# Two operand sums moved from VectorE to accumulating DMAs, and an eighth seven-product pair

## The diff under test

The S pairs were 4, 7, 10, 12, 14, 16 and 17; they are now 4, 6, 8, 10, 12, 14, 16 and 17: eight where there were seven. From the third of them (pair 8) on, VectorE no longer makes D1 and D3: B11 and B22 are loaded a second time, from HBM straight into one of three sums buffers, and two accumulating DMAs from GpSimd's queue add B12 to them. The columns of the sums are reordered so that SC, D1, SA, D3 are the first half, in three buffers, and SB, D2, SD, D4 the second, in one. The low part of the sums is made in two halves of 1280 columns, and in the pairs with the DMAs the low parts of the plain blocks come before the sums that need D1. A raw buffer of an S pair is loaded again after its sums as well as its low parts. The input of the first small layer shares the sums' space.

```diff
+SUM_SLOTS = 3
+FIRST_BY_DMA = 2
...
-KINDS = "PPPPSPPSPPSPSPSPSSPP"
+KINDS = "PPPPSPSPSPSPSPSPSSPP"
...
-SC, D1, SB, D2, SA, D3, SD, D4 = columns(P, 512, P, 512, P, 512, P, 512)
+SC, D1, SA, D3, SB, D2, SD, D4 = columns(P, 512, P, 512, P, 512, P, 512)
+SUMS_1, SUMS_2 = slice(SC.start, D3.stop), slice(SB.start, D4.stop)
...
+    def by_dma(p):
+        return KINDS[p] == "S" and strassen.index(p) >= FIRST_BY_DMA
...
+    blocks_at = {(p - 1 if KINDS[p - 1] == "P" else p): p for p in range(pairs) if by_dma(p)}
...
-        sums = sb("sums", [P, pair_width], F32)
+        half_width = pair_width // 2
+        all_sums = sb("sums", [P, (SUM_SLOTS + 1) * half_width], F32)
+        sums_1 = [all_sums[:, s * half_width:(s + 1) * half_width] for s in range(SUM_SLOTS)]
+        sums_2 = all_sums[:, SUM_SLOTS * half_width:(SUM_SLOTS + 1) * half_width]
...
             for p in range(RAW_SLOTS, pairs):
                 s = p % RAW_SLOTS
+                if p in blocks_at:
+                    q = blocks_at[p]
+                    k = strassen.index(q)
+                    if k >= SUM_SLOTS:
+                        sp.wait_ge(sums_lo, 2 * (k - SUM_SLOTS) + 1)
+                    b11_b22 = pair_dram[q, :, B11.start:B11.start + 2 * apart].rearrange("p (u v) -> p u v", u=2)
+                    d1_d3 = sums_1[k % SUM_SLOTS].rearrange("p (u v) -> p u v", u=2)
+                    sp.dma_start(d1_d3[:, :, D1], b11_b22[:, :, 0:batch]).then_inc(
+                        blocks_loaded[k % SUM_SLOTS], 16)
                 if p - RAW_SLOTS < EARLY:
                     sp.wait_ge(early_lo, 2 * ((p - RAW_SLOTS) * TC + 1))
                 elif KINDS[p - RAW_SLOTS] == "P":
                     sp.wait_ge(lo_ready, tiles_split(p - RAW_SLOTS, TC - 1))
                 else:
                     sp.wait_ge(plain_lo, 2 * strassen.index(p - RAW_SLOTS) + 2)
+                    sp.wait_ge(sums_made, 5 * strassen.index(p - RAW_SLOTS) + 6)
...
-                    act.wait_ge(sums_made, made + 3)
-                    act.activation(hi[summed][:, 0:D2.stop], sums[:, 0:D2.stop], ACT.Copy).then_inc(sums_hi, 1)
+                    if by_dma(p):
+                        act.wait_ge(d1_summed, 16 * n_by_dma(p))
+                        act.wait_ge(d3_summed, 16 * n_by_dma(p))
+                    act.wait_ge(sums_made, made + 2)
+                    act.activation(hi[summed][:, SUMS_1], sums_1[strassen.index(p) % SUM_SLOTS], ACT.Copy).then_inc(sums_hi, 1)
                     act.wait_ge(sums_made, made + 5)
-                    act.activation(hi[summed][:, D2.stop:D4.stop], sums[:, D2.stop:D4.stop], ACT.Copy).then_inc(sums_hi, 1)
+                    act.activation(hi[summed][:, SUMS_2], sums_2, ACT.Copy).then_inc(sums_hi, 1)
...
+                    sums_a = sums_1[k % SUM_SLOTS]
+                    by_half = sums_a.rearrange("p (u v) -> p u v", u=2)
+
+                    def low_parts():
+                        if slots_free_at[p]:
+                            dve.wait_ge(pairs_used, slots_free_at[p])
+                        dve.wait_ge(plain_hi, 2 * k + 2)
+                        if k:
+                            for cols in PLAIN:
+                                low_part(plain, r, cols, plain_lo)
+                        else:
+                            low_part(plain, r, PLAIN_1, plain_lo, 2)
+
                     if k:
-                        dve.wait_ge(sums_lo, k)
+                        dve.wait_ge(sums_lo, 2 * k)
...
                     dve.tensor_tensor(by_half[:, :, SC], x[:, A11.start:A21.stop].rearrange("p (u v) -> p u v", u=2),
-                                      by_tile[:, :, A21], ALU.subtract).then_inc(sums_made, 1)
-                    if k:
+                                      by_tile[:, :, A21], ALU.subtract).then_inc(sums_made, 2 if by_dma(p) else 1)
+                    if by_dma(p):
+                        low_parts()
+                        dve.wait_ge(d1_summed, 16 * n_by_dma(p))
+                    elif k:
                         dve.tensor_tensor(by_half[:, :, D1], b11_b22, b12_twice, ALU.add).then_inc(sums_made, 1)
...
                     dve.wait_ge(sums_made, made + 2)
-                    dve.tensor_tensor(sums[:, SB.start:D2.stop], sums[:, SC.start:D1.stop], x[:, A22.start:B22.stop],
+                    dve.tensor_tensor(sums_2[:, 0:P + batch], sums_a[:, SC.start:D1.stop], x[:, A22.start:B22.stop],
                                       ALU.add).then_inc(sums_made, 1)
                     dve.wait_ge(sums_made, made + 3)
-                    dve.tensor_tensor(sums[:, SD], x[:, A12], sums[:, SB], ALU.subtract).then_inc(sums_made, 1)
-                    dve.tensor_tensor(sums[:, D4], sums[:, D2], x[:, B21], ALU.add).then_inc(sums_made, 1)
-
-                    if slots_free_at[p]:
-                        dve.wait_ge(pairs_used, slots_free_at[p])
-                    dve.wait_ge(plain_hi, 2 * k + 2)
-                    if k:
-                        for cols in PLAIN:
-                            low_part(plain, r, cols, plain_lo)
-                    else:
-                        low_part(plain, r, PLAIN_1, plain_lo, 2)
+                    sb_, d2, sd, d4 = columns(P, batch, P, batch)
+                    dve.tensor_tensor(sums_2[:, sd], x[:, A12], sums_2[:, sb_], ALU.subtract).then_inc(sums_made, 1)
+                    dve.tensor_tensor(sums_2[:, d4], sums_2[:, d2], x[:, B21], ALU.add).then_inc(sums_made, 1)
+                    if not by_dma(p):
+                        low_parts()
+                    dve.wait_ge(sums_hi, 2 * k + 1)
+                    dve.tensor_tensor(lo[summed][:, SUMS_1], sums_a, hi[summed][:, SUMS_1].bitcast(F32),
+                                      ALU.subtract).then_inc(sums_lo, 1)
                     dve.wait_ge(sums_made, made + 5)
                     dve.wait_ge(sums_hi, 2 * k + 2)
-                    dve.tensor_tensor(lo[summed][:, :], sums[:, :], hi[summed][:, :].bitcast(F32),
+                    dve.tensor_tensor(lo[summed][:, SUMS_2], sums_2, hi[summed][:, SUMS_2].bitcast(F32),
                                       ALU.subtract).then_inc(sums_lo, 1)
...
+        @block.gpsimd
+        def _(pool):
+            for p in strassen:
+                if by_dma(p):
+                    b12 = pair_dram[p, :, B12]
+                    sums_a = sums_1[strassen.index(p) % SUM_SLOTS]
+                    pool.wait_ge(blocks_loaded[strassen.index(p) % SUM_SLOTS], 16 * ((n_by_dma(p) - 1) // SUM_SLOTS + 1))
+                    if n_by_dma(p) > 1:
+                        pool.wait_ge(d1_summed, 16 * (n_by_dma(p) - 1))
+                        pool.wait_ge(d3_summed, 16 * (n_by_dma(p) - 1))
+                    pool.dma_start(sums_a[:, D1], b12, accum_op=ALU.add).then_inc(d1_summed, 16)
+                    pool.dma_start(sums_a[:, D3], b12, accum_op=ALU.add).then_inc(d3_summed, 16)
...
                 pe.wait_ge(sums_hi, 2 * k + 2)
                 five(hi, hi, starts=first)
-                pe.wait_ge(sums_lo, k + 1)
+                pe.wait_ge(sums_lo, 2 * k + 2)
                 five(hi, lo)
                 end = five(lo, hi, stops=last)
```

More of the change, by code:

```diff
@@ L90, in build, with n_by_dma @@
     assert not slots_free_at[first_s]
+    def by_dma(p):
+        return KINDS[p] == "S" and strassen.index(p) >= FIRST_BY_DMA
+    def n_by_dma(p):
+        return strassen.index(p) - FIRST_BY_DMA + 1
+    blocks_at = {(p - 1 if KINDS[p - 1] == "P" else p): p for p in range(pairs) if by_dma(p)}
     def loads(p):
@@ L117, in build @@
         ones_block = nc.const_aps.tensor(1.0, [P, P], BF16)
-        x_act = sb("x_act", [P, 4, batch], F32)
         h1_act = sb("h1_act", [P, P], F32)
@@ L121, in build @@
         y = sb("y", [quarters, P], F32)
-        q1_copy, v_sum, u_sum, c21_part, c22_part = (sums[:, n * batch:(n + 1) * batch] for n in range(5))
+        q1_copy, v_sum, u_sum, c21_part, c22_part = (all_sums[:, n * batch:(n + 1) * batch] for n in range(5))
+        x_act = all_sums[:, 5 * batch:9 * batch].rearrange("p (b n) -> p b n", b=4)
         x_acc = [psum(f"x_acc{b}", [P, batch]) for b in range(4)]
@@ L150, in build @@
         sums_made = sem("sums_made")
+        blocks_loaded = [sem(f"blocks_loaded{n}") for n in range(SUM_SLOTS)]
+        d1_summed = sem("d1_summed")
+        d3_summed = sem("d3_summed")
         pairs_used = sem("pairs_used")
@@ L180, in _ @@
                 sp.dma_start(raw[p][:, at(t, ALL)], pair_dram[p, :, at(t, ALL)]).then_inc(tile_loaded[n - 1], 16)
+            apart = B22.start - B11.start
             for p in range(RAW_SLOTS, pairs):
                 s = p % RAW_SLOTS
+                if p in blocks_at:
[7 more added lines that the diff above has]
+                        blocks_loaded[k % SUM_SLOTS], 16)
                 if p - RAW_SLOTS < EARLY:
@@ L294, in _ @@
                     b12_twice = x[:, B12].rearrange("p (u v) -> p u v", u=1).broadcast_to([P, 2, batch])
+                    sums_a = sums_1[k % SUM_SLOTS]
```

(14 more changed lines are left out.)

## What the kernel has to compute

```python
out1 = white_features @ w_in.T + b_in        # [512, 5120] @ [5120, 256]
out2 = black_features @ w_in.T + b_in        # the same weights
x = clip(concatenate([out1, out2], axis=1), 0, 1)
x = clip(x @ w_h1.T + b_h1, 0, 1)            # 512 -> 32
x = clip(x @ w_h2.T + b_h2, 0, 1)            # 32 -> 32
return x @ w_out.T + b_out                   # 32 -> 1, all in fp32
```

## Where the time went without the edit

| | busy us | share of the span |
|---|---|---|
| TensorE matmul | 111.1 | 96% |
| VectorE | 103.8 | 90% |
| ScalarE | 63.3 | 55% |
| GpSimd | 0.2 | 0% |

### Its profile

One profiled execution on the slowest core, in us unless ns is written; L12 is line 12 of the kernel. 1 busy time (PEld: TensorE's weight loads), 2 busy tenths in 40 slices (PEclk: granted clock), 3 DMA queues, 4 the chain that ended last, 5 costly groups with the idle time before them and its releaser, 6 DMA issues.

```text
span 115.6 us, 1341 instructions
## 1 busy us (share of the span) xinstructions
PE 111.1 (96%) x531; PEld 90.5 (78%) x531; DVE 103.8 (90%) x103; ACT 63.3 (55%) x62; POOL 0.2 (0%) x4
## 2 busy tenths in 40 slices
PE   7899999999999999999999999999999999999981
PEld 7767888888888888888888888888888886886850
DVE  0549898999999999999999999999999999999942
ACT  4449873599923996069609931991390599200000
POOL 0000000000000000000000000000000000000000
PEclk9999999999999999999999999999999999999999
DMA  3999999999789595895948576675960000000000
GB/s 66 402 358 411 425 420 422 432 418 429 294 273 422 223 333 165 340 418 167 397 102 354 135 319 181 281 227 227 280 221 0 0 0 0 0 0 6 0 0 1
DMA packets 4342, 26.44 MB, mean 229 GB/s; under 512 B 748, under 2 KB 1008, under 8 KB 2416
## 3 DMA queue, kind: packets, MB, share of 16 engines
q1 hardware_dynamic: 4192, 26.22, 59.7%
q10 hardware_dynamic: 144, 0.13, 0.6%
HBM read 26.35 MB, written 0.00 MB: 228 GB/s over the span
## 4 chain that ended last, share of the span: by engine, by line
DVE 51%; DMA 20%; PE 14%; issue 9%; SPq 3%; ACT 1%; DVEq 0%
DVE lo L256 23%; DMA raw<-features 20%; DVE lo L328 11%; PE x_acc L374 10%; DVE sums L308 6%; DVE sums L312 4%; DVE sums L316 4%; SPq L180 3%; DVE sums L305 2%; PE q L413 1%; PE q L492 1%; ACT hi L210 1%; PE x_acc L413 1%; SPq L177 1%; PE q L514 0%
## 5 line engine op out<-in xcount | busy, mean ns | idle before, releaser
L256 DVE TENSOR_TENSOR lo<-raw,hi 128x2560 fp32r<-128x2560 f32 (+6 forms) x38 | 53.3, 1435 | 2.6 <-ACT hi L210 2.3
L210 ACT ACTIVATE hi<-raw 128x1280 fp32r<-128x1280 f32 (+5 forms) x45 | 43.8, 1033 | 7.1 <-DMA raw<-features 6.9
L374 PE MATMUL x_acc<-lo,hi 128*128 128x512 f32 x104 | 33.4, 390 | 0.0
L374 PE MATMUL x_acc<-hi 128*128 128x512 f32 (+1 forms) x106 | 29.8, 389 | 0.6 <-ACT hi L210 0.3
L374 PE MATMUL x_acc<-hi,lo 128*128 128x512 f32 x104 | 30.1, 390 | 0.0
L374 PEld LDWEIGHTS x_acc<-hi 128*128 128x128 f32 x106 | 19.5, 188 | 5.6 <-ACT hi L210 0.8
L246 ACT ACTIVATE hi<-sums 128x1280 fp32r<-128x1280 f32 x7 | 8.9, 1277 | 26.3 <-DVE sums L312 26.3
L374 PEld LDWEIGHTS x_acc<-lo,hi 128*128 128x128 f32 x104 | 19.4, 188 | 4.3 <-DVE lo L256 0.4
L374 PEld LDWEIGHTS x_acc<-hi,lo 128*128 128x128 f32 x104 | 19.5, 188 | 4.0
L328 DVE TENSOR_TENSOR lo<-sums,hi 128x2560 fp32r<-128x2560 f32 x7 | 19.7, 2819 | 0.2 <-ACT hi L248 0.2
L413 PE MATMUL q<-lo,hi 128*128 128x512 f32 x28 | 8.7, 393 | 0.3 <-DVE lo L328 0.3
(11 more groups left out here) (35 smaller groups left out, 47.6 us busy)
## 6 DMA issues: line engine op xcount, KB each, us to landing
raw<-features SPq DMA_DIRECT2D x15, 1280.0 KB, 5.6
raw<-features SPq DMA_DIRECT2D x9, 640.0 KB, 9.8
raw<-features SPq DMA_DIRECT2D x2, 256.0 KB, 3.5
par<-params SPq DMA_DIRECT2D x1, 131.0 KB, 5.6
raw<-features ACTq DMA_DIRECT2D x1, 128.0 KB, 3.2
h_bias<-bias_rows SPq DMA_DIRECT2D x2, 0.5 KB
y_bias<-bias_rows SPq DMA_DIRECT2D x1, 0.0 KB
out<-y SPq DMA_DIRECT2D x1, 2.0 KB
```

Source lines behind the costliest of these rows:

```text
L210: act.activation(hi[s][:, cols], raw[r][:, cols], ACT.Copy).then_inc(signal, 1)
L256: dve.tensor_tensor(lo[s][:, cols], raw[r][:, cols], hi[s][:, cols].bitcast(F32), ALU.subtract).then_inc(signal, n)
L374: return pe.matmul(x_acc[b][:, cols], w_part[s][:, at(t, slice(half * P, (half + 1) * P))], x_part[s][:, at(t, x_cols)], start=start, stop ...
```

## On the chip

The edit cost 3.5% of the run time.

The changed kernel took 121.19 us (median of six runs, 120.76 to 123.89) against 116.88 us before: a ratio of 1.035, interval 1.032 to 1.038. The profiled execution took 121.33 us with a span of 119.5 us. Medians here are of all runs, while ratios leave disturbed ones out (of these six the two at 122.95 and 123.89 us, without which the median is 120.98 us), so a difference of two medians can be off by up to 0.4 us.

A forecast was written before the change was run, and what follows sets the result against it. VectorE, slowed by waits for ScalarE to about 10.65 us per period against TensorE's 10.2, was to bound the kernel and start the last joins about 3 us later: 116.9 + 2.9 = 119.8 us, range 117.8 to 121.4.

The forecast's parts named there:

- Main cause: VectorE's period becomes about 10.65 us, slower than TensorE's 10.2, while S pairs alternating from pair 4 spend its lead.
- lead: VectorE's head start, won over earlier plain pairs, by which it got by at a 10.88 us period against 10.2 of matmuls.
- VectorE's wait for ScalarE: Between D4 and the next plain pair's low part: ScalarE needs about 3.7 us, VectorE has 2.74, waits about 0.95 per period.
- The DMAs should be ready: Loads and sums by DMA: blocks issued over 20 us ahead, about 370 GB/s needed, below the 427 GB/s seen.
- strongest way to the other side: ScalarE splits early enough, VectorE keeps 9.7 us, TensorE alone sets the end: about 116.2 us; no chance of its own given.
- The rest is unchanged: After the last joins start, about 3 us later, nothing else changes: 116.9 + 2.9 = 119.8 us.

## Afterwards

### Why the prediction was right on the time and where a step of it missed

The forecast was 119.8 us, slower by 2.5%; measured were 121.19 us, slower by 3.5%.

- **Main cause, as forecast.** VectorE waits for ScalarE in each period and has no lead left to absorb it. Its waits for ScalarE rose from 2.5 to 7.1 us while its work stayed (103.8 and 103.3 us), which together is 4.1 us, and the span grew by 3.9 us. Its period for a plain and a seven-product pair is 10.73 us against TensorE's 10.2 us, and the alternation from pair 4 on gives it no run of plain pairs to catch up in. VectorE then comes late in the last of two adjacent seven-product pairs: TensorE stood still for 1.97 us there. With the old seven pairs and the DMAs VectorE waited as long (7.6 us) but had only 99.0 us of work, and the kernel took 117.4 us. With all sums back on VectorE it hardly waited (2.3 us) but had 109.5 us of work, and the kernel took 123.2 us. With both things that hold VectorE back removed (ScalarE's order mended, the additions left out) it took 115.8 us; with the order mended and the additions kept, but no longer waiting for one another, 116.3 us. So without these obstacles eight pairs come out 0.6 to 1.1 us under the kernel before. Seven pairs without them were not run.
- **VectorE's wait for ScalarE.** Forecast was that moving the low parts ahead of D4 leaves ScalarE three operations to do in 2.74 us, a wait of about 0.95 us and a period of about 10.65 us. Measured: 0.86 us and 10.73 us; the two halves of the sums' low part take 2.98 us and not 2.74, so that the wait is shorter and the period longer than forecast. Pair 8 was forecast to start on VectorE at 42.2 us, pair 16 at 84.8 and pair 17 at 91.7; they started at 41.73, 84.64 and 92.29 us. Splitting the plain pair earlier on ScalarE alone gave 119.1 us.
- **The step that failed: "The DMAs should be ready".** The forecast took the sums made by DMA to be there whenever VectorE and ScalarE want them, at no cost. It went by bytes, about 370 of 427 GB/s, and by blocks issued over 20 us ahead. The blocks were early, but the additions were not. The DMA engines were full at 315 to 388 GB/s: 3.15 MB of additions took 15.4% of their time, and as copies 7.6%. Each pair's additions also waited for those of the pair before, in steps of 11.1 to 13.7 us, so that the last landed at 95.61 us. ScalarE started on them late, and VectorE waited for it 0.45 us in pair 16 and 0.47 us in pair 17. These 0.92 us are most of the 1.2 us by which the low part of pair 17's sums ended later than forecast (99.88 us instead of 98.7), and the time was 1.4 us above the forecast. With the additions left out the kernel took 120.4 us, 0.8 less.
- **What a late sum hides.** With ScalarE's order mended, the additions became the limit at 119.1 us; when they no longer waited for one another it fell to 116.3 us, the same DMA work with a wait less, and with copies in place of the additions to 115.7 us. The two obstacles run side by side, so each alone gave 0.8 or 2.1 us, and both 5.4 us. The forecast saw only one of them. Its strongest way to the other side, 116.2 us if ScalarE splits early enough, is what the kernel does with both removed (115.8 and 116.3 us), but that edit alone gave 119.1 us. That the forecast came within 1.4 us all the same is in part luck: in the order as it was, the late additions were mostly hidden behind the wait for ScalarE.
- **"The rest is unchanged" held for the time.** Behind its gap TensorE's granted clock fell to 0.50, 1.2 GHz. TensorE's 15 matmuls from 98.16 to 103.51 us took 5.35 us, against 3.4 us at 0.227 us each; about 0.6 us of the difference is the wait for the sums' low part. But the blocks of the last pair wait for VectorE's joins, the first of which ended at 108.71 us, and TensorE started these blocks at 108.96 us, so that the clock can have cost 0.25 us at most. From the start of the joins to the end of the span it is 13.5 us here, as in the kernel with ScalarE's order alone mended, whose clock stayed at 1.00. Executions of the changed kernel with a mean granted clock of 1.000 and 0.997 took 121.06 and 120.89 us, and two with 0.986 took 121.33 and 120.76 us.

### What to carry to other kernels

When work leaves a busy engine, look at what the new order makes its helper do in a shorter time: here 1.22 us left VectorE, and 0.86 us came back as a wait for ScalarE. Before an engine is given additional work in exchange for fewer matmuls, compare the periods of both and ask how much lead is left; a period of 10.73 against 10.2 us ends as a stall at the densest place. The chain that ended last names one of several parallel limits: removing the additions, to which it gave 51% of the span, brought 0.8 us, and only both edits brought the 5.4 us. Busy time and waits of the limiting engine, added up, say more: they grew by 4.1 us, the span by 3.9 us.

### What the runs showed of the hardware

- An accumulating DMA from HBM into SBUF took twice the DMA engines' time of a copy of the same size (15.4% against 7.6% of the span for 3.15 MB, 1728 against 960 packets, in two kernels that differ in this alone). The Trainium skill, "Collectives: The Full Stack", in "The bandwidth ceiling: the fold count and why AG ≠ RS ≠ AR", puts the price of the addition in a collective's reduction down to two source reads, where a copy has one. The doubled time here agrees with that; no run here shows the reads themselves.
- GpSimd's instruction for an accumulating DMA took 0.86 and 1.22 us for the two of a pair, where the copies took 0.54 us each (in the first pair 1.01 and 1.23 us, and as copies 0.67 and 0.54 us).
- A gap of 1.97 us in TensorE's work was followed by a granted clock of 0.50 from 100 to 102 us, and so was one of 2.50 us in the kernel with all sums on VectorE. After gaps of 1.35 us (ScalarE's order alone) and 1.65 us (without additions) the clock stayed at 1.00 in each 2 us up to 104 us. The clock's fall doesn't come in every execution of the changed kernel: one has a mean granted clock of 1.000.
